# Products of the mixing in pairs of row groups, and the FFN's token shift as two halves from ScalarE

**Profiler page.** The page is one execution under the profiler, slowest core; times in us unless marked ns, Lnnn a source line. Parts: engine busy times, 40 slices in busy tenths (PEclk is TensorE's granted clock), DMA queues, the critical chain, the costliest instruction groups (busy, mean ns, idle before and its releaser), DMA issues. The chain is left out here.

```text
span 2306.2 us, 34734 instructions
## 1 busy us (share of the span) xinstructions
PE 1971.5 (85%) x12548; PEld 1364.5 (59%) x12548; DVE 1993.5 (86%) x2788; ACT 904.6 (39%) x1793; POOL 1118.4 (48%) x818
## 2 busy tenths in 40 slices
PE   6778898889898889899889889888889888999746
PEld 3556665556666556666555666555666555666624
DVE  3698899988999898899898989998898998899872
ACT  3334434344433443434444443434443334444111
POOL 1344555454555554455545455545455555445431
PEclk8999999999999999999999999999999999999877
DMA  5232232222232232232222223222223222222220
GB/s 199 76 86 83 79 88 78 82 78 81 83 91 79 80 83 79 78 89 78 82 81 79 85 82 88 79 81 77 83 82 87 80 81 83 76 76 81 78 60 9
DMA packets 86136, 189.17 MB, mean 82 GB/s; under 512 B 18800, under 2 KB 35312, under 8 KB 84944
## 3 DMA queue, kind: packets, MB, share of 16 engines
q1 hardware_dynamic: 64464, 170.19, 25.8%
q10 hardware_dynamic: 21504, 16.78, 2.4%
HBM read 161.78 MB, written 16.78 MB: 77 GB/s over the span
## 5 line engine op out<-in xcount | busy, mean ns | idle before, releaser
L605 DVE TENSOR_TENSOR_SCAN S<-wrep,S 128x1024 f32<-128x1024 f32 x256 | 605.8, 2366 | 3.4
L430 POOL TENSOR_TENSOR xf<-xf,xa 128x512 f32<-128x512 f32 x160 | 321.9, 2012 | 285.5 <-DVE xf L570 281.1
L446 POOL COPY S<-s 128x8 f32<-128x8 f32 x256 | 283.5, 1108 | 310.2 <-PE bank L1071 276.7
L614 DVE TENSOR_TENSOR S<-S,rT 128x1024 f32<-128x1024 f32 x256 | 363.3, 1419 | 3.4
L596 DVE TENSOR_TENSOR S<-vrep,kT 128x1016 f32<-128x1016 f32 x256 | 341.5, 1334 | 0.0
L400 POOL TENSOR_SCALAR rstd<-mv 128x1 f32<-128x1 f32 (+1 forms) x96 | 102.3, 1066 | 489.5 <-DVE mv L534 302.1
L1071 PE MATMUL bank<-S,slide 128*32 128x256 f32 x2048 | 176.1, 418 | 130.5 <-DVE S L614 130.5
L570 DVE SCALAR_TENSOR_TENSOR xf<-bank,par,sx 128x128 f32<-128x128 f32 x640 | 179.1, 341 | 59.2 <-PE bank L1031 56.4
L957 PE MATMUL bank<-xf,Wk 128*128 128x128 f32 x1024 | 128.4, 286 | 66.9 <-ACT prob L778 63.6
L402 POOL TENSOR_TENSOR hrs<-hrs,mhalf 128x32 f32<-128x32 f32 x32 | 175.5, 5486 | 2.7
L1071 PEld LDWEIGHTS bank<-S,slide 128*32 128x32 f32 x2048 | 41.5, 111 | 224.0 <-DVE S L614 161.7
(11 more groups left out here) (124 smaller groups left out, 3607.1 us busy)
## 6 DMA issues: line engine op xcount, KB each, us to landing
vrep<-v_dram SPq DMA_DIRECT2D x256, 512.0 KB
xc<-x_c SPq DMA_DIRECT2D x32, 256.0 KB, 2.6
xs<-x_s SPq DMA_DIRECT2D x32, 256.0 KB, 3.0
xres<-xin SPq DMA_DIRECT2D x32, 256.0 KB, 2.4
v_dram<-vT ACTq DMA_DIRECT2D x32, 256.0 KB, 2.3
out<-rr ACTq DMA_DIRECT2D x32, 256.0 KB, 2.9
Wv<-big_w SPq DMA_DIRECT2D x1, 1024.0 KB, 8.2
Wk<-big_w SPq DMA_DIRECT2D x1, 1024.0 KB, 10.0
```

Source lines behind the costliest of these rows:

```text
L430: po.tensor_tensor(xf[:, b, :, :], xf[:, b, :, :], xa[:, :, 1:P + 1], ALU.add).then_inc(pool_mid.sem, 1)
L446: po.tensor_copy(S[:, u % 2, :, 0], s0[:, p, k:k + UJ]).then_inc(pool_wkv.sem, 1)
L605: ve_.tensor_tensor_scan(s, wrep[:, u % C, :, :].rearrange("p j t -> p (j t)"), s, 0.0, ALU.mult, ALU.add).then_inc(dve_wkv.sem, 1)
L614: ve_.tensor_tensor(s, s, rT[:, p, u % C, :].unsqueeze(1).broadcast_to([P, UJ, P]), ALU.mult).then_inc(dve_wkv.sem, 1)
```

**Starting point.**

| | before |
|---|---|
| median of 3 runs | 2310.33 us |
| the profiled execution's own time | 2308.37 us |
| its span in the profile | 2306.2 us |
| mean granted TensorE clock | 0.953 |
| VectorE (DVE) busy | 1993.5 us, 86% |
| TensorE matmul (PE) busy | 1971.5 us, 85% |
| TensorE weight load (PEld) busy | 1364.5 us, 59% |
| GpSimd (POOL) busy | 1118.4 us, 48% |
| ScalarE (ACT) busy | 904.6 us, 39% |

**Task.**

```python
Mn = conv(Wn, inorm(x_c)); Mm = conv(Wm, inorm(x_s))
A  = softmax(einsum('bct,bcs->bts', Mn, Mm))
x  = conv(Wo, einsum('bcs,bts->bct', conv(Wl, x_s), A)) + x_c
...
xa  = ln(x, ln1_w, ln1_b)
sx  = concat([state[:, 1:2] - xa[:, :1], xa[:, :-1] - xa[:, 1:]], axis=1)
xxx = tanh((xa + sx * maa_x) @ maa_w1).reshape(b, l, 5, DM)
xxx = einsum('blfd,fde->blfe', xxx, maa_w2)              # the mixing products
xk, xw, xv, xr, xg = xa + sx * (maa_stack + xxx)         # one each
w = exp(-exp(time_decay + tanh(xw @ td_w1) @ td_w2))     # the decay
...                                                      # recurrence over tokens, group norm, gate
x1  = x + og * g @ Wo.T
xc  = ln(x1, ln2_w, ln2_b)
sx2 = concat([state[:, 0:1] - xc[:, :1], xc[:, :-1] - xc[:, 1:]], axis=1)   # the FFN's token shift
xk2 = xc + sx2 * ffn_maa_k
xr2 = xc + sx2 * ffn_maa_r
out = x1 + sigmoid(xr2 @ Wfr.T) * (square(relu(xk2 @ Wfk.T)) @ Wfv.T)
```

**Change tried.** The mixing products of v and w, and those of k and r, are issued as pairs, chunk by chunk in turn, each from its own 32 contraction rows; r's product moves forward in the order and its mixing step on VectorE moves ahead of the fifth read. The first decay product is made twice, into both halves of the partitions, and the second is split over the two halves of the contraction rows and over two banks, so the list of bank users has one more entry. For the FFN's shift, ScalarE writes four halves straight from PSUM: the token's own part, scaled by ln2 times (1 - mix), into xk2 and xr2, and the part passed to the next token, scaled by ln2 times mix, into xp2; VectorE adds them with two additions. GpSimd prepares the scales once, and each batch's state column in one multiplication where it was a copy.

```diff
 FRONT_JOBS = [(j, st) for j, st in (x.split(":") for x in (
-    "Tx:mid Mn:att Mm:att V:att W1:mid S0:att S1:att Mv:mid Mw:mid S2:att S3:att Mk:mid Vp:mid D1:mid "
-    "Kp:mid Mr:mid D2:mid T0:att T1:att T2:att T3:att Mg:mid Rp:mid O:att G:mid").split())]
+    "Tx:mid Mn:att Mm:att V:att W1:mid S0:att S1:att Mv:mid Mw:mid S2:att S3:att Mk:mid Mr:mid Vp:mid "
+    "D1:mid Kp:mid D2:mid E2:mid T0:att T1:att T2:att T3:att Mg:mid Rp:mid O:att G:mid").split())]
 BACK_JOBS = [(j, st) for j, st in (x.split(":") for x in
...
             po.tensor_scalar(gnh[:, :, :], gn, 0.5, None, ALU.mult).then_inc(pool_const, 1)
+            ln = par[:, COLS["ln2_w"]:COLS["ln2_w"] + 2 * C].rearrange("p (k c) -> p k c", k=2)
+            for i, name in enumerate(("ffn_maa_k", "ffn_maa_r")):
+                mix = par[:, COLS[name]:COLS[name] + C].unsqueeze(1).broadcast_to([P, 2, C])
+                po.tensor_tensor(prev[:, i, :, :], ln, mix, ALU.mult).then_inc(pool_const, 1)
+            eng.wait_ge(pool_const, 12)
+            for i in range(2):
+                po.tensor_tensor(here[:, i, :, :], ln, prev[:, i, :, :], ALU.subtract).then_inc(pool_const, 1)
             for c in range(C):
...
                 eng.wait_ge(dve_tail.sem, v1)
-                po.tensor_copy(xc2[:, :, 0], st0[:, p, :]).then_inc(pool_tail.sem, 1)
+                mix = par[:, COLS["ffn_maa_k"]:COLS["ffn_maa_k"] + 2 * C].rearrange("p (k c) -> p k c", k=2)
+                po.tensor_tensor(xp2[:, :, :, 0], st0[:, p, :].unsqueeze(1).broadcast_to([P, 2, C]), mix,
+                                 ALU.mult).then_inc(pool_tail.sem, 1)
...
-            def tail_shift(n, m, p):
-                eng.wait_ge(act_tail.sem, act_tail.count("xc2", n))
+            def tail_mix(n, m, p):
                 eng.wait_ge(pool_tail.sem, pool_tail.count("xc20", n))
-                ve_.tensor_tensor(sx2[:, :, :], xc2[:, :, 0:P], xc2[:, :, 1:P + 1],
-                                  ALU.subtract).then_inc(dve_tail.sem, 1)
-                eng.wait_ge(dve_tail.sem, dve_tail.count("sx2", n))
-                eng.wait_ge(pe_tail.sem, pe_tail.count("FK", n - 1))
-                eng.wait_ge(pe_fin.sem, pe_fin.count("FR", n - 1))
-                for dst, mix in ((xk2, "ffn_maa_k"), (xr2, "ffn_maa_r")):
-                    for c in range(C):
-                        last = ve_.scalar_tensor_tensor(dst[:, c, :], sx2[:, c, :], col(mix, c), xc2[:, c, 1:P + 1],
-                                                        ALU.mult, ALU.add)
-                    last.then_inc(dve_tail.sem, 1)
+                for i, (dst, label) in enumerate(((xk2, "xk"), (xr2, "xr"))):
+                    eng.wait_ge(act_tail.sem, act_tail.count(label, n))
+                    ve_.tensor_tensor(dst[:, :, :], dst[:, :, :], xp2[:, i, :, 0:P], ALU.add).then_inc(dve_tail.sem, 1)
...
                 if t: tail_gate(*t)
+                if m: mid_mix(*m, 3)
                 if w: wkv_read(*w, 4)
...
                 if w: wkv_outer(*w, 5)
-                if m: mid_mix(*m, 3)
                 if w: wkv_scan(*w, 5)
...
                 if w: wkv_scan(*w, 7)
-                if t: tail_shift(*t)
+                if t: tail_mix(*t)
                 if w: wkv_read(*w, 7)
...
                 eng.wait_ge(pe_mid.sem, pe_mid.count("D1", n))
-                sc.activation(dt[:, :], bank_of("D1")[0:DD, 0:P], ACT.Tanh).then_inc(act_mid.sem, 1)
+                sc.activation(dt[:, :], bank_of("D1")[:, 0:P], ACT.Tanh).then_inc(act_mid.sem, 1)
...
                 for c in range(C):
-                    last = sc.activation(ez[:, c, :], bank_of("D2")[:, c * P:(c + 1) * P], ACT.Exp,
+                    ps = bank_of("D2" if c < 2 else "E2")
+                    last = sc.activation(ez[:, c, :], ps[:, c % 2 * P:(c % 2 + 1) * P], ACT.Exp,
                                          bias=col("time_decay", c))
...
                 eng.wait_ge(dve_tail.sem, dve_tail.count("xr2", n - 1))
-                for c in range(C):
-                    last = sc.activation(xc2[:, c, 1:P + 1], bank_of("Tx2")[:, c * P:(c + 1) * P], ACT.Identity,
-                                         bias=col("ln2_b", c), scale=col("ln2_w", c))
-                last.then_inc(act_tail.sem, 1)
+                eng.wait_ge(pe_fin.sem, pe_fin.count("FR", n - 1))
+                for i, dst in enumerate((xk2, xr2)):
+                    for c in range(C):
+                        ps = bank_of("Tx2")[:, c * P:(c + 1) * P]
+                        sc.activation(dst[:, c, :], ps, ACT.Identity,
+                                      bias=here[:, i, 1, c:c + 1], scale=here[:, i, 0, c:c + 1])
+                        last = sc.activation(xp2[:, i, c, 1:P + 1], ps, ACT.Identity,
+                                             bias=prev[:, i, 1, c:c + 1], scale=prev[:, i, 0, c:c + 1])
+                    last.then_inc(act_tail.sem, 1)
...
-            def mid_M(n, m, p, f):
-                i = MIX.index(f)
+            def mid_M(n, m, p, fs):
+
                 eng.wait_ge(act_mid.sem, act_mid.count("tx", n))
-                eng.wait_ge(*bank_free(f"M{f}", n))
-                w, x_ = (w2g[:, :], txg[:, :]) if f == "g" else (w2[DM * i:DM * i + DM, :], tx[DM * i:DM * i + DM, :])
-                for c in range(C):
-                    last = pe.matmul(bank_of(f"M{f}")[:, c * P:(c + 1) * P], w[:, c * P:(c + 1) * P], x_,
-                                     start=True, stop=True)
-                last.then_inc(pe_mid.sem, 1)
+                for f in fs:
+                    eng.wait_ge(*bank_free(f"M{f}", n))
+                for c in range(C):
+                    for f in fs:
+                        i = MIX.index(f)
+                        w, x_ = (w2g[:, :], txg[:, :]) if f == "g" else \
+                            (w2[DM * i:DM * i + DM, :], tx[DM * i:DM * i + DM, :])
+                        last = pe.matmul(bank_of(f"M{f}")[:, c * P:(c + 1) * P], w[:, c * P:(c + 1) * P], x_,
+                                         start=True, stop=True)
+                        if c == C - 1:
+                            last.then_inc(pe_mid.sem, 1)
...
                 for c in range(C):
-                    last = pe.matmul(bank_of("D1")[0:DD, 0:P], tw1[:, c, :], xf_of("w")[:, c, :],
+                    last = pe.matmul(bank_of("D1")[:, 0:P], tw1[:, c, :], xf_of("w")[:, c, :],
                                      start=(c == 0), stop=(c == C - 1))
...
                 eng.wait_ge(*bank_free("D2", n))
-                for c in range(C):
-                    last = pe.matmul(bank_of("D2")[:, c * P:(c + 1) * P], tw2[:, c * P:(c + 1) * P], dt[:, :],
+                eng.wait_ge(*bank_free("E2", n))
+                for c in range(2):
+                    pe.matmul(bank_of("D2")[:, c * P:(c + 1) * P], tw2[0:DD, c, :], dt[0:DD, :],
+                              start=True, stop=True)
+                    last = pe.matmul(bank_of("E2")[:, c * P:(c + 1) * P], tw2[DD:P, c, :], dt[DD:P, :],
                                      start=True, stop=True)
...
                 if a: att_S(*a, 1)
-                if m: mid_M(*m, "v")
+                if m: mid_M(*m, "vw")
                 if w: wkv_sum(*w, 2)
-                if m: mid_M(*m, "w")
                 if a: att_S(*a, 2)
                 if a: att_S(*a, 3)
-                if m: mid_M(*m, "k")
+                if m: mid_M(*m, "kr")
                 if t: tail_Tg(*t)
...
                 if m: mid_P(*m, "k", "Kp", "Wk")
-                if m: mid_M(*m, "r")
                 if w: wkv_sum(*w, 4)
...
         "maa_w2": a["L1_maa_w2"].reshape(5 * DM, E),
-        "td_w1": chunked(a["L1_td_w1"]),
-        "td_w2": a["L1_td_w2"],
+        "td_w1": chunked(np.concatenate([a["L1_td_w1"]] * 2, axis=1)),
+        "td_w2": a["L1_td_w2"].reshape(DD, 2, 2, P).transpose(1, 0, 2, 3).reshape(P, 2, P),
     }
```

More of the change, by code:

```diff
@@ L31 @@
 U = C * HS // UJ
-CONSTS = 10 + C
+CONSTS = 14 + C
 LAG = {"att": 0, "mid": 1, "wkv": 2, "tail": 3, "fin": 4}
@@ L118, in build @@
         gnh = sb("gnh", [P, 2, C])
+        here = sb("here", [P, 2, 2, C])
+        prev = sb("prev", [P, 2, 2, C])
         W = {name: sb(name, [P, C, E]) for name in BIG}
@@ L122, in build @@
         w2g = sb("w2g", [DM, E])
-        tw1 = sb("tw1", [P, C, DD])
-        tw2 = sb("tw2", [DD, E])
+        tw1 = sb("tw1", [P, C, 2 * DD])
+        tw2 = sb("tw2", [P, 2, P])
         xc = sb("xc", [P, 2, E])
@@ L148, in build @@
         xf = sb("xf", [P, 3, C, P])
-        dt = sb("dt", [DD, P])
+        dt = sb("dt", [P, P])
         ez = sb("ez", [P, C, P])
@@ L175, in build @@
         nmr2 = sb("nmr2", [P, 1])
-        xc2 = sb("xc2", [P, C, P + 1])
-        sx2 = sb("sx2", [P, C, P])
+        xp2 = sb("xp2", [P, 2, C, P + 1])
         xr2 = sb("xr2", [P, C, P])
@@ L219, in build @@
         dve_wkv = Steps(sem("dve_wkv"), units("a s q"))
-        dve_tail = Steps(sem("dve_tail"), "o1 var o3 og x1 st ag nm sx2 xk2 xr2")
+        dve_tail = Steps(sem("dve_tail"), "o1 var o3 og x1 st ag nm xk2 xr2")
```

(10 more changed lines are left out.)

**Predicted.** It took VectorE's in-order stream as the bound, about 66 us a step. Some 5 us gained from the FFN shift and 5 us lost to paired products cancel, giving 2309 us, range 2282 to 2336.

**Effect.** New time over old: 1.0066, so slower.

The changed kernel takes 2324.48 us, the median of 13 runs (2301.96 to 2334.61), against 2309.23 us for the kernel before on the same chips (13 runs, 2301.74 to 2311.19). The ratio is 1.0066 with a 95% interval of 1.0041 to 1.0091: slower by some 15 us. The profiled execution took 2317.75 us, less than the median. The mean granted TensorE clock goes with the time from run to run: 0.953 in the run of 2301.96 us, 0.946 in the profiled one, 0.938 in the run of 2334.61 us.

The account below looks back on a forecast made before the run.

Parts of the forecast that it names:

- the two terms cancel: VectorE's stream: some 5 us gained at the FFN shift against 5 us lost waiting for paired mixing products, leaving 2309 us.
- gain of 5 us from the FFN shift: VectorE's FFN block: 0 to 0.3 us a step saved by two additions, some 5 us in all.
- The loss that it priced: VectorE's waits for mixing products: the first ends with its partner, some 0.15 us a step, 5 us in all.
- the sentence on the other side: TensorE without row-group overlap, plus rotated banks making products wait for softmax readers: 2340 us; slower by over 0.3% had 0.35.
- row groups that don't overlap: TensorE's paired mixing products: the first comes a whole product later, about 1 us in each of 32 steps.
- Two smaller readings: A steady batch step of about 66 us, and transposes feeding ScalarE's FFN activations coming about when they did before.

**Why the prediction missed the slowdown.**

**The main cause.** For the pairs, r's mixing product had to move ahead of v's projection in the list of products that rotate through four PSUM banks, and this put v's projection and the first decay product one place on. They now share banks with the softmax's third and fourth score chunk, so TensorE waits 51.3 and 60.7 us there, over the span, for ScalarE. In most steps this costs 0.3 us, which the shorter FFN block gives back, and the ordinary step is 68.30 us before and after. In five of the first 29 steps of the profiled execution the step was over 70 us, up to 73.20; in each of the five v's projection took 5.27 to 6.69 us where 3.81 is usual, the output projection came late, and VectorE waited 1.20 to 2.84 us for it. TensorE's granted clock was 0.55 to 0.71 on average while the slow product ran, and 1.00 in the ordinary step shown. With v's projection moved to a bank that was free, the later products thereby moved back one place, and all else of the change kept, the kernel took 2295.0 us, a ratio of 0.9938 to before, and no step was over 70 us. With the banks kept and needless matmuls in the two waits, it took 2302.8 us, a ratio of 0.9975. The first shows that the order of the banks makes the loss, the second that the low clock makes it: the same waits without it don't. It takes both, a late start and the lower clock: with the FFN shift alone, where v's projection starts without a wait, it took over 4 us in 12 steps, and the ten of these among the first 29 took 68.5 us each.

**The step that failed: "the two terms cancel".** The prediction set a gain of 5 us from the FFN shift against a loss of 5 us from the paired products, as the first of a pair ends only with its partner, and gave 2309 us; measured are 2324.48. The loss that it priced did not show: VectorE's waits for mixing products fell from 56.4 to 45.1 us. The loss that came had no term in the sum: the waits of TensorE for the banks, though the order of the list of bank users stood in the diff, and the lower clock. The banks appear only in the sentence on the other side ("the rotated banks make further products wait for the softmax's readers", 2340 us), as the smaller part of a case whose larger part, row groups that don't overlap, did not occur. The pairs with their banks, without the FFN shift, measured a ratio of 1.0177, a loss of some 42 us, where the prediction had 5 us. Two smaller readings were off as well: a step is 68.30 us and not about 66, and ScalarE's activations for the FFN, said to come when they did, start 0.3 us later in the step.

**The pairs do overlap.** It was left open whether two row groups run side by side. They do: sixteen records took 1.16 us where eight had taken 1.15. The Trainium skill, "TensorE: Matmul & The Clock Gate", "The mechanism", says that tiles of the array in different row groups overlap; by that rule a pair takes hardly longer than one, and the trace agrees. The 61.6 us by which TensorE's busy time fell did not make it faster: because of the waits in front of v's projection and the decay product, the output projection ended 0.3 us later in an ordinary step than before.

**The FFN shift was sized about rightly.** The prediction said that ScalarE's sixteen activations, at most 6.0 us, would take back nearly all that two additions save on VectorE, leaving 0 to 0.3 us a step. The trace has 5.7 us for the sixteen, 1.20 us of waiting for ScalarE in an ordinary step, 36.3 us over the span, and a block of 2.47 us for 2.81. The FFN shift alone measured 2305.78 us, a ratio of 0.9983 (0.9973 to 0.9992), or 3.3 us against the 5 us forecast.

**What the clock did.** In the longest step TensorE had been busy for 3.96 of the 8.5 us before v's projection, at a granted clock of 1.00, and the clock then fell to its lower level for a part of it. In the other four long steps the clock was at 0.50 already in the 3.7 to 5.4 us before v's projection, behind a wait of 1.8 to 2.2 us for a score product. In the ordinary step shown TensorE had been busy for 4.68 of the 8.6 us before, and the clock stayed at 1.00. The Trainium skill, "TensorE: Matmul & The Clock Gate", "What's actually happening", says that a block in hardware sets the clock "based on how busy the PE has been recently". The trace agrees in that filling the two waits (1.8 and 2.0 us) with matmuls raised the mean granted clock from 0.946 to 0.956. Why the clock falls in some steps and not in others with nearly the same pattern is open.

**What is left open.** The changed kernel's times spread from 2302 to 2335 us and its profile shows an execution of 2317.75 us, so the number of long steps in the median execution was not seen. Some 5 of the 18.3 us of its long steps came before v's projection started: in three of the five VectorE waited 1.29 to 1.85 us for an early score product, where 0.49 is usual. In two of these three the granted clock in the 21.7 us up to that product was 0.84 on average, for 0.92 in the ordinary step shown. The third, of 71.30 us, began with a read of VectorE that came late, its last wait named "issue", and TensorE waited 4.51 us for it instead of 3.28. Long steps at the same place came with the needless matmuls (71.38 us) and with the shift alone (74.02 us); the cause of that late read is not known. Nor is it known why the pairs without the FFN shift had 18 long steps where the whole change had five.

**What to carry to other kernels.**

When buffers rotate in the order of a list, a new entry or a moved one changes the partner of every later product: write down for each product whose reader it waits for, before and after. A wait on TensorE that ends in time can still cost, since the clock may be lower for the work behind it; look at what that work feeds and how much slack it has. Neither less busy time nor the mean granted clock says whether the change helps: the fastest variant here had a mean of 0.938, and the kernel before had 0.953.

**What the runs showed of the hardware that was not expected.**

Needless matmuls made a kernel faster: four of 128x512 in each step, ahead of two products that wait 1.8 and 2.0 us, took the changed kernel from 2324.5 to 2302.8 us. One product, the same 32 matmul records, took 3.81 us at a granted clock of 1.00 and 6.69 us at 0.55. And a lower clock cost little where the work had slack: with v's projection in the other bank, k's projection took 5.44 us instead of 3.81, the output projection still ended 0.02 us before VectorE was ready for it, and such steps were 68.1 us long, where the shortest ones with both projections at their usual length were mostly 67.6 us.
